# Tiles without tokens and the waits of the additions in a mixture of experts

## The diff under test

Pad rows now carry 1.0 in a fourth column, `PAD_COL`, and the token number of row `p` of a spare tile is `TOK + p`. When VectorE makes a tile's destinations, it adds `tile % 4 * 128` to those of pads, so the pads of four consecutive tiles go to different rows. `tile_new` is 16 only for a tile at which an expert starts that has tokens: for an expert with none, the number compared with the tile's index is moved out of reach by `2 * NS`, and spare tiles have no such number. VectorE does five more small steps in the table for it.

```diff
-PADS = (1 + U) * P
+A_COL, W_COL, T_COL, PAD_COL = range(R, R + 4)
+PADS = FLIGHT * P
...
-            fill(pad_row[:, :, T_COL], pattern=[[P, U]], base=TOK + P, channel_multiplier=1)\
-                .then_inc(s["pad_ready"], 1)
+            fill(pad_row[:, :, T_COL], pattern=[[0, U]], base=TOK, channel_multiplier=1).then_inc(s["pad_ready"], 1)
+            pool.memset(pad_row[:, :, PAD_COL], 1.0).then_inc(s["pad_ready"], 1)
+            pool.memset(pad_big[:, :, PAD_COL], 1.0).then_inc(s["pad_ready"], 1)
...
+            link(dve.tensor_tensor(tf[:, 4, :], tf[:, a, :], tf[:, 1, :], ALU.subtract))
+            link(dve.tensor_tensor(tf[:, 5, :], tf[:, 1, :], ti[:, 1, :], ALU.subtract))
+            link(dve.scalar_tensor_tensor(out=tf[:, 6, :], in0=tf[:, 5, :], scalar=float(2 * NS), in1=tf[:, 4, :],
+                                          op0=ALU.mult, op1=ALU.add))
             shared_z(NT - 2)
...
-            dve.tensor_scalar(tab[:, :, 2], ts[:, 2, :], 0.0, 16.0, ALU.is_equal, ALU.mult)\
-                .then_inc(s["tab_ready"], 1)
+            link(dve.tensor_tensor(
+                ge[:, :, :], iota_t[:, :].rearrange("p (s a) -> p s a", a=1).broadcast_to([P, 2, E1]),
+                tf[:, 6, :].rearrange("p (a e) -> p a e", a=1).broadcast_to([P, 2, E1]), ALU.is_equal))
+            link(dve.tensor_reduce(ts[:, 2, :], ge[:, :, :], AX.X, ALU.add))
+            dve.tensor_scalar(tab[:, :, 2], ts[:, 2, :], 16.0, None, ALU.mult).then_inc(s["tab_ready"], 1)
...
-                    dve.tensor_copy(tok_i[:, w:w + 1], row_t[:, w, T_COL:T_COL + 1])\
-                        .then_inc(s["tok_ready"], 1)
+                    dve.scalar_tensor_tensor(
+                        out=tok_i[:, w:w + 1], in0=row_t[:, w, PAD_COL:PAD_COL + 1], scalar=float(w % FLIGHT * P),
+                        in1=row_t[:, w, T_COL:T_COL + 1], op0=ALU.mult, op1=ALU.add).then_inc(s["tok_ready"], 1)
```

More of the change, by code:

```diff
@@ L35 @@
 ROW = R + 4
-A_COL, W_COL, T_COL = R, R + 1, R + 2
-PADS = (1 + U) * P
+A_COL, W_COL, T_COL, PAD_COL = range(R, R + 4)
+PADS = FLIGHT * P
 FOLDS = [E1, *range(E1)]
@@ L84, in adaln_ffn_kernel @@
         tok_i = sb("tok_i", [P, V], U32)
-        tf = sb("tf", [P, 6, E1])
+        tf = sb("tf", [P, 7, E1])
         ti = sb("ti", [P, 2, E1], I32)
@@ L298, in _ @@
                 if step == 1:
-                    sp.wait_ge(s["pad_ready"], 2)
+                    sp.wait_ge(s["pad_ready"], 4)
                 if 1 <= step <= 4:
```

## The computation

```python
scores = jax.nn.sigmoid(x @ gate_w.T) + bias
topk_w, topk_idx = jax.lax.top_k(scores, TOPK)          # TOPK = 4 of E = 16
topk_w = topk_w / (jnp.sum(topk_w, axis=-1, keepdims=True) + 1e-20)
cw = jnp.sum(jax.nn.one_hot(topk_idx, E, dtype=x.dtype) * topk_w[..., None], axis=1)
g = jnp.einsum('th,eih->eti', x, Wg)
u = jnp.einsum('th,eih->eti', x, Wu)
zw = jax.nn.silu(g) * u * cw.T[:, :, None]
out = jnp.einsum('eti,ehi->th', zw, Wd)
out = out + jax.nn.silu(x @ Sg.T) * (x @ Su.T) @ Sd.T    # shared expert
return x + out
```

## The kernel as it stood

| what | before |
|---|---|
| time, median of 3 | 755.25 us (751.87 to 757.95) |
| profiled execution: its time, its span | 755.26 us, 753.5 us |
| TensorE busy over the span | 718.6 us (95%) |
| GpSimd busy over the span | 423.1 us (56%) |
| TensorE busy from 418 to 450 us | 29.70 of 32 us |
| TensorE busy from 500 to 560 us | 60.00 of 60 us |
| TensorE busy from 730 to 740 us | 4.21 us |
| `out<-y_sb,tok_i` from issue to landing, median (least, most) | 5.3 us (4.6, 5.9) |
| share of the chain that ended last, from 672 us on: these DMAs | 55.0% |

### One profiled run, no edit

How to read it: one execution, slowest core, us unless ns; L and a number is a source line. 1 busy time by engine, 2 the same in 40 slices (tenths; PEclk the granted TensorE clock), 3 DMA queues, 4 the chain that set the end, 5 groups by cost and what they waited for, 6 DMA issues and landing times.

```text
span 753.5 us, 19581 instructions
## 1 busy us (share of the span) xinstructions
PE 718.6 (95%) x4315; PEld 610.5 (81%) x4316; DVE 486.6 (65%) x1895; ACT 348.4 (46%) x965; POOL 423.1 (56%) x370
## 2 busy tenths in 40 slices
PE   8999999999999999999899989999999999999990
PEld 7889897888978789886468878888888888888870
DVE  4567675776867667668469756566666666666650
ACT  3323332343323323322169656666666666666650
POOL 5314654554655355427518458686746686763574
PEclk9999999999999999999999999999999999999995
DMA  6785332432323223327627569898968898986696
GB/s 212 252 312 189 91 121 64 124 125 78 110 74 119 70 82 118 108 97 269 246 76 104 77 80 142 111 142 105 131 81 106 111 140 109 134 110 78 86 141 83
DMA packets 67476, 94.35 MB, mean 125 GB/s; under 512 B 30432, under 2 KB 33120, under 8 KB 65248
## 3 DMA queue, kind: packets, MB, share of 16 engines
q0 software_dynamic: 26672, 42.23, 39.1%
q1 hardware_dynamic: 40752, 51.51, 22.1%
HBM read 39.63 MB, written 54.07 MB: 124 GB/s over the span
## 4 chain that ended last, share of the span: by engine, by line
PE 76%; DMA 10%; DVE 5%; issue 4%; POOLq 2%; ACT 2%; POOL 0%; DVEq 0%; ACTq 0%
PE bank L641 72%; DMA out<-y_sb,tok_i 9%; PE bank L858 2%; PE bank L694 1%; POOLq L458 1%; DMA wrow<-in_cond_w,cond_row 1%; DVE x L1061 1%; DVE xt L943 1%; DVE z_lo L896 0%; ACT yT L481 0%; POOLq L61 0%; PE bank L687 0%; DVE sg L1067 0%; ACT x1T L506 0%; ACT wd_hi L490 0%
## 5 line engine op out<-in xcount | busy, mean ns | idle before, releaser
L467 POOL DMA_INDIRECT out<-y_sb,tok_i x143 | 234.6, 1641 | 130.5 <-DMA out<-y_sb,tok_i 57.8
L398 POOL DMA_INDIRECT q_rows<-rows,slot_i x128 | 129.3, 1010 | 152.3 <-issue 131.3
L641 PEld LDWEIGHTS bank<-qxT,m_tile 128*128 128x128 f32 x1144 | 147.8, 191 | 20.9 <-issue 10.6
L641 PE MATMUL bank<-qxT,m_tile 128*128 128x128 f32 x1144 | 151.5, 275 | 4.1 <-ACT qxT L599 2.3
L633 ACT ACTIVATE y_sb<-bank,row_t 128x512 f32<-128x512 f32 x143 | 98.5, 688 | 92.3 <-PE bank L641 83.3
L641 PE MATMUL bank<-wd_hi,z_hi 128*128 x286 | 124.6, 436 | 0.2 <-issue 0.2
L641 PE MATMUL bank<-wd_lo,z_hi 128*128 x286 | 112.9, 395 | 0.0
L641 PE MATMUL bank<-wd_hi,z_lo 128*128 x286 | 111.6, 390 | 0.0
L1219 DVE TENSOR_TENSOR z<-sg,bank 128x256 f32<-128x256 f32 x143 | 60.2, 421 | 46.8 <-ACT sg L587 46.0
L896 DVE TENSOR_TENSOR z_lo<-z,z_hi 128x256 fp32r<-128x256 f32 x175 | 73.6, 420 | 0.7 <-ACT z_hi L518 0.7
L1256 DVE CAST tok_i<-row_t 128x1 uint32<-128x1 f32 x143 | 22.0, 154 | 76.9 <-ACT y_sb L633 76.9
(11 more groups left out here) (161 smaller groups left out, 1335.7 us busy)
## 6 DMA issues: line engine op xcount, KB each, us to landing
stage<-in_gate_up SPq DMA_DIRECT2D x17, 1024.0 KB, 6.4
xt<-in_x SPq DMA_DIRECT2D x32, 256.0 KB, 3.0
out<-x SPq DMA_DIRECT2D x30, 256.0 KB, 3.8
wd_raw<-in_down SPq DMA_DIRECT2D x14, 512.0 KB, 5.7
q_rows<-pad_big SPq DMA_DIRECT2D x16, 330.0 KB, 6.7
row_t<-q_rows SPq DMA_DIRECT2D x143, 10.0 KB
out<-y_sb,tok_i POOLq DMA_INDIRECT x143, 5.3
q_rows<-rows,slot_i POOLq DMA_INDIRECT x128
```

Source lines behind the costliest of these rows:

```text
L398: pool.indirect_dma_start(out=q_rows, out_offset=bass.IndirectOffsetOnAxis(ap=slot_i[:, t % U, k:k + 1], axis=0), in_=rows[:, t % U, k, :] ...
L467: pool.indirect_dma_start(out=out, out_offset=bass.IndirectOffsetOnAxis(ap=tok_i[:, p:p + 1], axis=0), in_=y_sb[:, p, :], in_offset=None, ...
L641: return pe.matmul(o, lhsT, rhs, start=start, stop=stop)
```

## Forecast, written ahead of the run

The prediction took GpSimd's late additions to set the end, with TensorE taking over once their backlog was gone: 755.25 - 10.5 (backlog) - 1.2 (TensorE's waits at experts 1 to 4) + 0.4 (table) = 744.0 us, range 741.0 to 750.5.

## Measured

The kernel now needs 1.3% less time.

The changed kernel takes 746.17 us (median of 4 runs, 743.49 to 747.48); the kernel before, with one more run beside them, 756.12 us (751.87 to 757.95). The ratio is 0.9872 with a 95% interval of 0.9836 to 0.9907: 1.3% faster, some 9.9 us. The profiled execution took 745.59 us, its span is 743.8 us in place of 753.5.

The account below looks back on a forecast made before the run.

Parts of the forecast that it names:

- the additions set the end, not TensorE: Second stage's end: GpSimd sends the last tile's addition at 746.03 us, some 10.5 us behind ScalarE's write of that tile.
- the price of the spare tile's wait: First spare tile: starts after 4.99 us idle where an unflagged tile has 0.30; 4.7 us saved, called certain.
- the end would fall back on TensorE before all waits had paid: Kernel's end: waits worth 12.1 us go, more than the backlog, so TensorE sets the end and 10.5 us are saved.
- the three experts' waits: Experts 12, 13 and 14, one tile each: each that is empty gives some 3.7 us, one with tokens nothing.
- that ceiling: Kernel's end: the additions' backlog of 10.5 us is the most that faster additions alone can give.
- The gain of 1.2 us for TensorE between 418 and 450 us: Experts 1 to 4: waits cost TensorE about 2.3 us; a good part goes too, some 1.2 us.
- Of experts 12 to 14 two were taken to be empty: Near the kernel's end: two of three single-tile experts guessed empty, giving 7.4 us; with one empty about 747.2, none 750.9.
- The table's cost: VectorE's tile table: five steps of about 0.2 us fit before its copy; three may push the shared expert; 0.4 us added.

## Review

### Why the prediction was nearly right, and where it missed

The main cause is shown. At the end of the kernel GpSimd sent its additions late, because at each flagged tile (the first of an expert, and the first spare one) it waits until all earlier additions have landed. Four such waits went: those of experts 12, 13 and 14, which hold no tokens, and that of the first spare tile. From the start of the last tile's `y_sb` to the start of its addition the lag fell from 11.58 to 2.38 us, and the time from 756.12 to 746.17 us. With the four flags put back and all else of the change kept, the lag was 11.41 us and the time 1.0007 of the kernel before (0.9983 to 1.0031).

- That the additions set the end, not TensorE, was right. So was the price of the spare tile's wait, forecast as 4.7 us: with that flag alone taken away the lag fell by 4.9 us, to 6.52, and the time was 5.2 us under that of the kernel before beside it (4.5 to 9.2 by the interval).
- That the end would fall back on TensorE before all waits had paid was right. With the spare tile's wait gone first, the three experts' waits, 3.7 us each by the forecast, would add up to 11.1 us; they brought 6.52 - 2.38 = 4.1 us. With the flag put back on expert 14 alone the lag was again 2.38 us, so the third of these waits was worth nothing. With the three experts' waits gone first, the spare tile's wait was worth only 5.12 - 2.38 = 2.7 us.
- The size of that ceiling was wrong by more than a microsecond. The end of the last `y_sb` (735.14) and the start of the last addition (746.03) are 10.9 us apart; the prediction took 10.5 us as recoverable, without saying where the other 0.4 go, and the lag fell by 11.58 - 2.38 = 9.2 us. Even with nothing to wait for, the last addition starts 2.38 us after the last `y_sb` does. In the changed kernel an earlier tile whose addition keeps up has `y_sb` started at 724.00, the destinations at 724.81 and the addition at 725.94: 1.94 us, where the prediction had left 1.1 (0.69 for the `y_sb` and those 0.4). The remaining 0.4 of the 2.38 us arise because the last three `y_sb` start about 1.6 us apart (731.06, 732.68, 734.34), faster than the 1.86 us in which GpSimd sends one.
- The gain of 1.2 us for TensorE between 418 and 450 us, from waits that would go there, did not come. It rested on some of experts 1 to 3 being empty. In the changed kernel they still wait 4.30, 4.07 and 4.04 us, so they hold tokens, and the last `y_sb` starts at 734.34 in place of 734.45 us. This is the step that failed in kind and not in size: the guess from one part of the list of experts to another. TensorE's longest idle time there did shrink, from 2.31 to 1.42 us, but by chance: with the same flags, the additions from the last of expert 0 to the first of expert 4 took 22.86 us in place of 23.73, and 23.24 to 24.19 in four kernels with flags put back, which are the same there.
- Of experts 12 to 14 two were taken to be empty, a guess that the trace could not support; all three are. It cost the forecast nothing, since the backlog is used up with two: the third wait was worth nothing.
- The table's cost, forecast as 0.4 us, does not show in the changed kernel's trace: its copy ran 0.58 us later (373.54 in place of 372.96), but the table's first step, ahead of every new one, already ran 0.57 us later. The five new steps fitted into the wait for TensorE, as the prediction said of them. Where the 0.57 us come from is open. They build up over the whole first stage (0.1 us at the first of its 32 tiles of 128 tokens, 0.4 at the thirteenth, 0.57 at the last), and among the four kernels with flags put back, whose code is the same up to there, the same point differs by over 1 us.

Together, in the profiled executions (755.26 us before, 745.59 after): 744.0 forecast, plus 1.3 us of the mis-sized ceiling (9.2 for 10.5), plus 0.7 us because the last `y_sb` came 0.11 us earlier and not 1.2 - 0.4 = 0.8, less 0.4 us because what follows the start of the last addition took 7.1 us in place of 7.5, is 745.6 us. That last difference nobody forecast, its cause is open, and by luck it takes back part of the ceiling's miss. By the medians the changed kernel came at 746.17 us, 2.2 above the forecast.

The Trainium skill, in "DMA: Bandwidth & Descriptors", section "Rules for kernel authors", says that an accumulating DMA reads its destination and writes it later, that a write landing in between is lost, and that one must wait for the earlier DMA's semaphore. No run here shows a lost write. But it says why the waits that are left can't go: tokens may be shared by two experts, while an expert without tokens shares nothing once its pads have rows of their own. That the pads' new rows cost or bring no time of their own is what the kernel with the four flags put back shows (ratio 1.0007).

### What to carry to other kernels

Where one engine sends the results of another, read the lag between them tile by tile: it says both which waits can pay and where they stop paying, and a wait with a long enough unflagged run behind it, at a faster pace than the producer's, is free. Here additions that were behind went out 1.86 us apart while tiles came every 2.39 us, and a lag of 8.8 us was back at 2.0 us 14 tiles later. Price waits together and from the end backwards, since the same wait was worth 4.9 us with the others in place and 2.7 us without them. And before taking a backlog as recoverable, look up what the lag is in a stretch where nothing is behind.

### What the runs showed of the hardware that was not expected

The releaser that the profile names can mislead at small gaps. In the changed kernel's timeline the additions near the end start some 2.4 us apart, each after 0.7 to 0.9 us of idle time put down to an earlier addition's DMA. The chain that ended last tells otherwise for the one at 725.94 us:

```profile
724.00 0.70 ACT y_sb L636
724.81 0.17 DVE tok_i L1267
725.19 0.53 issue
725.72 0.22 POOLq L461
725.94 4.00 DMA out<-y_sb,tok_i
729.98 0.52 issue
730.50 0.22 POOLq L461
730.73 4.67 DMA out<-y_sb,tok_i
```

The addition follows its own tile's `y_sb` and destinations, 1.94 us behind. The next but one, at 730.73 us, the chain puts down to the DMA sent at 725.94; but a tile without a flag waits for the fourth addition before it alone, here the one sent at 721.12, and 730.73 too stands 1.96 us behind its own `y_sb`, at 728.77. With the flag put back on expert 14 alone, additions that were behind went out mostly 1.86 us apart with 0.30 us of idle time, so a landing did not hold them up.

GpSimd's row of 1.55 us for one addition is not the addition: from issue to landing it took 5.4 us in the median in the changed kernel (5.3 before). The Trainium skill says the same in "Perfetto Trace Analysis", section "DMA Instruction — SWDGE (GPSIMD)": the profiler's end of such an instruction is when the last descriptor is written, not when the data has moved. This case's trace agrees that the row ends before the data has moved: the flagged tiles that wait start 5.5 to 6.7 us after the tile before them in the changed kernel, and not 1.86.

TensorE's own part of the second stage moved by a microsecond or two between traces for no reason that the change explains: from the first addition to the last `y_sb` it took 340.65 us before, 339.97 after, and 341.18 to 342.76 us in the four kernels with flags put back. The lags above were used because they leave it out. A part of it shows in the traces. Near 450 us TensorE sits idle for 2.31 us before the change and 1.42 after, and the granted clock stays at 1.00. With flags put back it sits idle there for 2.30 us (all four flags), 2.92 (the three experts), 2.09 (the spare tile) and 2.41 (expert 14 alone). In the last three of these the granted clock then stood at 0.50, the lower of its two levels (1.2 GHz), for about 3 us, as from 453 to 456 us with the three experts' flags back, and two tiles took 5.9 to 6.1 us from `y_sb` to `y_sb` in place of 4.4 to 4.6. With all four flags back it stayed at 1.00; why it fell in the one and not in the other is open, and so is the rest of the difference.
